# Four squares of the scores in a row on ScalarE, the token norm's root behind them

### Which function is being tuned?

```python
h = _L0_tok_ref(x, W, b, g1, b1, g2, b2)      # layer_norm(1024) -> @ W + b -> layer_norm(512) * g2 + b2
h = h + _L0_attn_ref(_layernorm(h), Wq, Wk, Wv, Wo, gamma, beta)
h = h + _L0_ffn_ref(_layernorm(h), gate_w, w_gate, w_up, w_down, sw_gate, sw_up, sw_down)
...
# in _L0_attn_ref: 16 heads of 32
attn = jnp.einsum('bqhd,bkhd->bhqk', q, k) ** 2
attn = jnp.where(mask, attn, 0.0)
o = jnp.einsum('bhqk,bkhd->bqhd', attn, v)
o = o / (jnp.swapaxes(jnp.sum(attn, axis=-1), 1, 2)[..., None] + EPS)
```

### Which lines change?

In ACT's `dense_turn` the one call that squared the first group and the call that squared the other three become one call for all four, and the root for tile t+1's token norm, which stood between them, comes behind it. Nothing else differs: the same instructions, operands and waits, in another order on ACT alone.

```diff
                 if not first:
                     x2_turned(t - 1)
                     x2_kept(t - 1)
-                scores_squared(t, (0,))
+                scores_squared(t, range(KH))
                 if not last:
                     root(1, h_mv, h_sd, t + 1, eps_tok)
-                scores_squared(t, (1, 2, 3))
                 if not first:
                     logits_taken(t - 1)
                 if not last:
```

### Where does the old version spend its time?

How to read it: one execution, slowest core, us unless ns; L and a number is a source line. 1 busy time by engine, 2 the same in 40 slices (tenths; PEclk the granted TensorE clock), 3 DMA queues, 4 the chain that set the end, 5 groups by cost and what they waited for, 6 DMA issues and landing times.

```text
span 817.6 us, 10899 instructions
## 1 busy us (share of the span) xinstructions
PE 669.3 (82%) x3552; PEld 337.9 (41%) x3552; DVE 299.5 (37%) x678; ACT 155.5 (19%) x349; POOL 167.7 (21%) x145
## 2 busy tenths in 40 slices
PE   4879899898988783899988887978987987988940
PEld 2344444444444352445534433534434433434510
DVE  2367889798897855211111110111111101110100
ACT  2122241322314112111111011111011111111110
POOL 1321313212142120213121121121121121210110
PEclk9969898898989956899999999999999999999985
DMA  8920510101102047799999999999999999999945
GB/s 264 410 79 13 178 49 0 48 4 44 40 8 95 13 154 252 239 293 314 325 314 305 326 308 308 353 325 311 350 331 323 363 321 325 359 311 368 303 101 101
DMA packets 60879, 182.47 MB, mean 223 GB/s; under 512 B 7058, under 2 KB 7186, under 8 KB 60218
## 3 DMA queue, kind: packets, MB, share of 16 engines
q1 hardware_dynamic: 50890, 158.06, 55.0%
q0 software_dynamic: 9968, 24.14, 13.8%
HBM read 165.27 MB, written 18.87 MB: 225 GB/s over the span
## 4 chain that ended last, share of the span: by engine, by line
DMA 50%; PE 21%; DVE 13%; issue 8%; ACT 3%; POOL 1%; SPq 0%; DVEq 0%; POOLq 0%; ACTq 0%
DMA ring<-in_w_down 10%; DMA work<-in_w_down 9%; DMA work<-in_w_gate 8%; DMA ring<-in_w_up 8%; DMA ring<-in_w_gate 8%; PE bank L1130 7%; DMA work<-in_w_up 6%; PE bank L1342 3%; PE bank L1125 3%; PE bank L1148 3%; PE bank L1252 2%; DVE work L963 1%; DVE st_h L821 1%; ACT work L662 1%; DMA out<-work,list_out 1%
## 5 line engine op out<-in xcount | busy, mean ns | idle before, releaser
L1130 PE MATMUL bank<-wmem,work 128*120 128x512 f32 x256 | 120.6, 625 | 0.9 <-ACT work L635 0.9
L1085 DVE COPY work<-bank 128x256 f32<-128x256 f32 x32 | 13.6, 424 | 276.1 <-PE bank L1350 276.1
L577 POOL DMA_INDIRECT out<-work,list_out x32 | 50.9, 1592 | 303.0 <-ACT work L742 186.2
L1342 PE MATMUL bank<-work 128*64 128x352 f32 x488 | 80.5, 469 | 19.2 <-DMA work<-in_w_up 12.3
L1342 PE MATMUL bank<-ring,work 128*64 128x352 f32 x512 | 82.0, 463 | 16.9 <-DMA ring<-in_w_up 14.5
L1252 PE MATMUL bank<-wmem,work 128*120 128x352 f32 x256 | 82.4, 477 | 0.9 <-DVE work L975 0.9
L1130 PEld LDWEIGHTS bank<-wmem,work 128*120 128x120 f32 x256 | 48.0, 195 | 60.1 <-issue 59.3
L531 POOL TENSOR_TENSOR work<-work,seen 120x480 f32<-120x480 f32 x32 | 46.0, 1466 | 120.9 <-ACT work L662 120.9
L1342 PEld LDWEIGHTS bank<-ring,work 128*64 128x64 f32 x512 | 40.3, 137 | 61.3 <-issue 43.3
L1148 PE MATMUL bank<-wmem,work 128*120 128x512 f32 x128 | 60.3, 617 | 5.9 <-issue 3.0
L1342 PEld LDWEIGHTS bank<-work 128*64 128x64 f32 x488 | 38.6, 138 | 61.7 <-issue 46.3
(11 more groups left out here) (131 smaller groups left out, 697.5 us busy)
## 6 DMA issues: line engine op xcount, KB each, us to landing
ring<-in_w_gate SPq DMA_DIRECT2D x32, 704.0 KB, 7.3
ring<-in_w_up SPq DMA_DIRECT2D x32, 704.0 KB, 6.3
work<-in_w_up SPq DMA_DIRECT2D x31, 704.0 KB, 5.7
work<-in_w_gate SPq DMA_DIRECT2D x30, 704.0 KB, 7.2
ring<-in_w_down SPq DMA_DIRECT2D x32, 512.0 KB, 5.6
work<-in_w_down SPq DMA_DIRECT2D x31, 512.0 KB, 5.3
ring<-in_w_down SPq DMA_DIRECT2D x16, 384.0 KB, 7.0
work<-in_w_down SPq DMA_DIRECT2D x15, 384.0 KB, 6.5
```

The lines of the kernel that those rows point to most:

```text
L577: nc.gpsimd.indirect_dma_start(out=out, out_offset=bass.IndirectOffsetOnAxis(ap=list_out[:, q:q + 1], axis=0), in_=ys[q], in_offset=None, ...
L1130: ins = pe.matmul(b[0:TILE, 0:cols], of[:, c, :], w[:, c, :], start=(c == 0), stop=(c == n - 1))
L1342: ins = pe.matmul(bank[b][CAP * h:CAP * h + CAP, 0:I], xgT[i][:, c, CAP * h:CAP * h + CAP], w[h][:, c, :], start=(c == 0), stop=(c == KH - 1))
```

### What were the times without the change?

| | |
|---|---|
| time, median of 3 runs | 820.86 us (818.09 to 825.34) |
| the profiled execution's own time | 819.23 us |
| its span | 817.6 us |
| PE busy | 669.3 us (82%) |
| DVE busy | 299.5 us (37%) |
| ACT busy | 155.5 us (19%) |
| POOL busy | 167.7 us (21%) |
| chain that ended last | DMA 50%, PE 21%, DVE 13%, issue 8%, ACT 3% |

### What did the forecast say?

The prediction took VectorE's chain to bound the dense stage, turn by turn. A loss of 0.8 us a turn over 6.5 turns made 5.2 us, so 826.0 us, range 821.0 to 831.0.

### What happened to the run time?

Slower: a run takes 0.59% more time than it did.

The kernel became slightly slower: 824.22 us against 819.31 us (medians of 22 runs each), a ratio of 1.0059 with a 95% interval of 1.0038 to 1.0080, or about 4.8 us (3.1 to 6.6). This ratio and those of the experiments are to the kernel before and take in only executions in the faster of the chip's two states.

What follows compares the result with a forecast made beforehand.

Steps and rivals of the forecast that it cites:

- the 5.2 of the sum: Whole kernel: 6.5 turns (seven have the root, the first without the copies that hold up the squares) x 0.8 = 5.2 us.
- The dense turn is bound by VectorE's chain.: Dense stage: each turn waits for VectorE's chain; the next turn's PE transposes idle 1.47 us until its last small sum.
- The multiply-add starts 0.93 us later.: Token norm, line 859 on VectorE: start moves from 226.02 to near 226.95, behind the later root and reciprocal.
- It starts behind the end of POOL's first product, so it misses it.: Line 859 would start near 226.95, behind the end of POOL's first masked product near 226.78.
- It is held by POOL's second product, ends 1.5 us later, and the routing's subtraction gives back 0.6.: Line 859 may be held to 228.28, ending 1.5 us later; line 933 would lose its wait of some 0.6 us.
- Net about 0.9 either way: Each dense turn with the root: about 0.9 us net loss, less if the hold is mild; taken as 0.8 us.
- The squares gain nothing.: ACT's squares: no gain, as POOL starts on the first, which doesn't move, and takes 1.5 us for each product.
- The end moves with the dense stage.: Later stage, where the weight stream fills the DMA engines: pushed back by about as much as the dense stage lengthens.
- The strongest way to the other side: Line 859 falls clear of POOL's products; its lost wait of 0.75 us pays for the later root; about 821 us.

### Why was the prediction right?

The measured 824.22 us lie inside the predicted range of 821 to 831, in the direction that was forecast, and the loss of 4.8 us is close to the 5.2 of the sum. The sum was put on the median of three runs, 820.86 us; on the 819.31 us of 22 runs it would have given 824.5. In what follows a looped turn is one of turns 1 to 5 of the dense stage, timed from VectorE's first copy (q's columns out of PSUM) to the next turn's.

The main cause is the later root of the token norm: behind four squares it ends so late that VectorE's multiply-add of the norm misses POOL's first masked product and is held by the second, and it ends 1.15 us later in every looped turn, of which 0.59 comes back.

*The dense turn is bound by VectorE's chain.* Right for the five looped turns: the next turn's first copy came 0.55 us later on average (34.84 to 35.39 us), just what VectorE lost between its first copy and the end of the routing's subtraction. It was not the whole story in turn 6, the last with a root: there VectorE waited for TensorE's q and k products, for 0.68 us in the trace before and 2.71 in a trace with the same instruction order in this turn, at a lower granted clock.

*The multiply-add starts 0.93 us later.* Right: 0.89.

*It starts behind the end of POOL's first product, so it misses it.* It did miss it, but with less to spare than the prediction's 0.17 us (226.78 and 226.95): that end came from a mean of 1.5 us a product, and the first product took 1.67 us by its own record, both before and after. After the change the second product's record starts at 230.41 and the multiply-add's at 230.40. That it missed at all was in part luck: with the root behind three squares it started 0.47 us ahead of the second product (227.72 and 228.19) and lost nothing.

*It is held by POOL's second product, ends 1.5 us later, and the routing's subtraction gives back 0.6.* The mechanism was right and the first size too large. It ended 1.15 us later, since the second product, with nothing of VectorE's beside it, took some 1.2 us and not 1.5; the subtraction gave back 0.59. That the product is what holds was shown by cutting it to a quarter of its columns: the multiply-add fell from 1.76 to 0.99 us with its start unmoved. That a whole product is a step was shown from both sides: with the root behind three squares the looped turn took 34.85 us, as before, and with one square more than the change 35.4 us in four turns of five, as with the change.

The Trainium skill says of this, on its page "SBUF — State Buffer", section "Who interferes with whom", that a VectorE instruction with two inputs from SBUF contends with a GpSimd instruction that reads SBUF, that the port pair which the two share is an exclusive lock, and that the order of issue decides which of them blocks. These traces agree: the multiply-add, which reads two tensors from SBUF, ended some 0.5 us behind the end of a product each time, and POOL's products went from a median of 1598 ns before to 1200 ns after, since fewer of them waited for VectorE (of the four in the turn shown, three took 1.60 us or more before and two after; the others took 1.20).

*"Net about 0.9 either way", taken as 0.8 us a turn.* This is the term that was mis-sized: 0.55 in the looped turns. The word "either way" was the flaw. A plain slope and a hold by products are not the same: with the multiply-add 0.42 us later a looped turn lost nothing, with 0.89 it lost 0.56. That the sum came out near all the same is partly luck: in the two traces turn 0 lost 0.9 us, and turns 6 and 7 together 2.0 us, a part of which is the clock and not the change. 5 x 0.55 = 2.75 us of the loss is shown turn by turn; about 0.7 more in turn 0 follows from the multiply-add's end there (5.91 to 6.64 us behind the first copy). In turn 6 some 0.6 is an estimate: the 2.66 us between the two traces less the 2.06 by which VectorE's wait for TensorE was longer. The rest, some 0.8 us of 4.8, isn't attributed, and is less than the interval of the total (3.1 to 6.6 us) can resolve.

*The squares gain nothing.* Right: POOL's products start on the first square, 3.36 us behind the first copy in both kernels (225.29 - 221.93 and 228.78 - 225.42).

*The end moves with the dense stage.* Right: from the last small sum of the dense stage to the end of the span it is 489.3 us before (817.6 - 328.31) and 489.5 us after (823.8 - 334.34).

*The strongest way to the other side*, that the multiply-add falls clear of the products and its wait pays for the later root, did not happen: the next product starts where one ends (228.78 + 1.67 = 230.45, and 230.41 by record), so the multiply-add, coming later than the first, met the second.

### What carries over to other kernels?

A tiny operation on a chain (a root of 120 numbers, 0.3 us) belongs in front of bulk work that another engine isn't waiting for yet. Grouping like operations on an engine saved nothing here, since no wait between them disappeared. Where two engines hold each other off, the cost of a delay can be a step, as here: look which instruction of the other engine the delayed one now meets, and read the length of an instruction against the same form elsewhere (0.75 and 1.76 us here) to see how much of it is waiting.

### What did the runs show of the hardware?

The engines do not meet at semaphores alone, as the opening has it: no semaphore stands between the token norm's multiply-add and POOL's masked products, and yet each waited for the other. The recorded length of the VectorE instruction holds this wait: the same multiply-add was recorded with 1.50, 1.06, 1.76, 1.27 and 0.99 us, by when it met which product, and the same form with 0.75 us where it was not held.

Which of the two goes first was seen in two cases. Started 0.47 us ahead of the second product (227.72 and 228.19, the root behind three squares), while the first was still running, the multiply-add went ahead of the second. With the change the two records start together (230.40 and 230.41), and the multiply-add had to let the whole second product pass. Where between these two the order turns was not measured.
